# A pipelined attention and expert layer: split expert table, one product for scores and first layer, new instruction orders

**Profile.** How to read it: one execution, slowest core, us unless ns; L and a number is a source line. 1 busy time by engine, 2 the same in 40 slices (tenths; PEclk the granted TensorE clock), 3 DMA queues, 4 the chain that set the end, 5 groups by cost and what they waited for, 6 DMA issues and landing times.

```text
span 1919.0 us, 63488 instructions
## 1 busy us (share of the span) xinstructions
PE 1836.4 (96%) x25286; PEld 1489.1 (78%) x25286; DVE 1629.5 (85%) x4120; ACT 1237.6 (64%) x2514; POOL 1065.0 (56%) x775
## 2 busy tenths in 40 slices
PE   4899999999999999999999999999999999999974
PEld 3688888878888887887888888788888878878762
DVE  5577888888888899888889888888988988898765
ACT  2566676666667666666766666666666676666642
POOL 0455565565565566556556655655655565565522
PEclk7899999999999999999999999999999999999985
DMA  4011122122112112112211211221121121122121
GB/s 145 9 26 37 41 46 46 40 42 44 39 44 44 37 42 44 44 38 46 42 38 44 44 44 38 41 45 40 44 44 39 40 44 44 38 47 43 44 48 28
DMA packets 337972, 83.09 MB, mean 43 GB/s; under 512 B 277007, under 2 KB 336879, under 8 KB 337903
## 3 DMA queue, kind: packets, MB, share of 16 engines
q1 hardware_dynamic: 337902, 82.12, 19.6%
HBM read 48.51 MB, written 33.55 MB: 43 GB/s over the span
## 4 chain that ended last, share of the span: by engine, by line
PE 93%; DVE 4%; POOL 1%; ACT 1%; issue 1%; SPq 0%; DMA 0%; POOLq 0%; ACTq 0%; DVEq 0%
PE pa L439 29%; PE ps L518 6%; PE pa L446 6%; PE pb L418 6%; PE ps L505 6%; PE ps L469 5%; PE ps L476 4%; PE pc L652 3%; PE pc L538 3%; PE pa L418 3%; PE ps L562 3%; PE pb L425 3%; PE pb L610 3%; PE pb L513 2%; PE ps L520 2%; PE pb L430 2%
## 5 line engine op out<-in xcount | busy, mean ns | idle before, releaser
L1106 POOL TENSOR_TENSOR yve<-ymv,eps 128x1 f32<-128x1 f32 x64 | 12.1, 190 | 547.3 <-DVE ymv L1007 547.3
L439 PE MATMUL pa<-wq,xnTs 128*128 128x512 f32 x768 | 213.4, 414 | 0.0
L439 PE MATMUL pa<-wv,y 128*128 128x512 f32 x768 | 210.4, 410 | 1.9 <-ACT kn L782 0.3
L439 PE MATMUL pa<-wk,y 128*128 128x512 f32 x768 | 211.8, 411 | 0.0
L1098 POOL TENSOR_TENSOR rn<-nrg,mhalf 128x16 f32<-128x16 f32 x64 | 203.4, 3177 | 4.2 <-DVE nrg L1055 3.7
L1086 POOL TENSOR_TENSOR rn<-nrg,mhalf 128x16 f32<-128x16 f32 x64 | 186.6, 2915 | 17.7 <-DVE nrg L1033 11.6
L439 PEld LDWEIGHTS pa<-wv,y 128*128 128x128 f32 x768 | 134.8, 188 | 32.3 <-issue 5.4
L1091 POOL TENSOR_TENSOR bd<-vm,pick 128x1024 f32<-128x1024 f32 x64 | 121.9, 1905 | 65.3 <-PE pc L652 61.5
L439 PEld LDWEIGHTS pa<-wq,xnTs 128*128 128x128 f32 x768 | 137.4, 192 | 24.9 <-ACT kcat L736 0.3
L439 PEld LDWEIGHTS pa<-wk,y 128*128 128x128 f32 x768 | 134.7, 188 | 27.8
L1103 POOL TENSOR_TENSOR pr<-pr,rden 128x1056 f32<-128x1056 f32 x64 | 135.9, 2123 | 2.9 <-DVE rden L927 2.9
(11 more groups left out here) (222 smaller groups left out, 5206.1 us busy)
## 6 DMA issues: line engine op xcount, KB each, us to landing
xT<-in_xT SPq DMA_DIRECT2D x64, 128.0 KB, 2.4
x<-in_x SPq DMA_DIRECT2D x64, 128.0 KB, 2.1
x1d<-x SPq DMA_DIRECT2D x64, 128.0 KB, 1.7
kxdr<-kxn SPq DMA_DIRECT2D x64, 128.0 KB, 1.7
vm<-kxdr SPq DMA_DIRECT2D x128, 64.0 KB, 2.8
odr<-o SPq DMA_DIRECT2D x256, 32.0 KB, 2.0
on<-odr SPq DMA_DIRECT2D x64, 128.0 KB, 2.1
xb<-x1d SPq DMA_DIRECT2D x64, 128.0 KB, 2.1
```

The lines of the kernel that those rows point to most:

```text
L439: last = mm(bank, part(lhs(a_, k)), part(rhs(b_, k)), start=(n == 0), stop=(n == 3 * CK - 1))
```

**Old kernel.**

| | before |
|---|---|
| median of 3 runs | 1917.88 us |
| profiled execution: time / span | 1920.77 us / 1919.0 us |
| mean granted TensorE clock | 0.977 |
| TensorE busy | 1836.4 us, 96% |
| VectorE busy | 1629.5 us, 85% |
| ScalarE busy | 1237.6 us, 64% |
| GpSimd busy | 1065.0 us, 56% |
| chain that ended last | TensorE 93%, VectorE 4%, GpSimd 1%, ScalarE 1% |

**Task.**

```python
# branch 1: modulated linear layer, then causal attention with 16 heads of 64 and 2 null keys
y  = clip(((x * style) @ W.T) * demod + bias, -256, 256)
q  = l2norm(layernorm(y) @ Wq) * q_scale          # per head
k  = l2norm(y @ Wk) * k_scale;  v = y @ Wv        # null keys and values put in front
x1 = x + softmax(8 * q @ k.T + alibi + causal) @ v @ Wout
# branch 2: modulated linear, mixing of the 64 positions' heads by a small attention, modulated linear
kx = modulated_linear(x1, k_w) + k_b
o  = softmax(scores of kx against itself, 16 heads of 16 values) @ kx
z  = modulated_linear(o, o_w) + o_b
# expert layer on z
gate of 8 clusters and of 64 tiles: calibrate(z @ signatures.T);  e = best tile of the best cluster
h    = gelu(z @ compress_w1 + b1);  comp = tanh(h @ compress_w2 + b2)        # 256 -> 64 -> 2
mag  = relu(comp @ w1[e] + b1[e]) @ w2[e] + b2[e]                            # grid of 16
yy   = z + mag * directions[e] * scale
out  = x1 + layernorm(yy) * gamma + beta
```

**Modification.** Four things are changed. The expert table is split into a high and a low fp32r part, and the gather becomes two fp32r products that add up in PSUM (322 columns each, one of them padding). The scores (72 columns) and the first layer (64 columns, before taken transposed in a product of its own) become one product of 136 columns; the hidden layer is then transposed on TensorE once for two tiles, and the second layer is one product for two tiles. The stages lie up to two steps further apart: the pipeline has 11 steps behind the newest tile where it had 9. The order of the operations in the step is a new one on all five engines. The core of the diff, with the new order of TensorE cut to its calls:

```diff
-            first, last = 12, T - 2
+            first, last = 14, T - 2
...
-            for i in range(last, T + 9):
+            for i in range(last, T + 11):
...
 TensorE, gather:
-                    mm(pb[:, 0:GATH], ohT[:, :], gath[:, :], start=True, stop=True).then_inc(S("gathered"), 1)
+                    for a in range(2):
+                        last = mm(pb[:, 0:GATH + 1], part(ohT[:, :]), part(gath2[:, a, :]), start=(a == 0), stop=(a == 1))
+                    last.then_inc(S("gathered"), 1)
 TensorE, scores and first layer:
-                    for k in range(CK):
-                        mm(pb[:, C:C + NS], zT[:, k, :], wsc[:, k, 0:NS],
-                           start=(k == 0), stop=(k == CK - 1), skip_group_check=True)
-                    for k in range(CK):
-                        last = mm(pb[0:CH, C + P:C + 2 * P], wsc[:, k, NS:NS + CH], zT[:, k, :],
-                                  start=(k == 0), stop=(k == CK - 1), skip_group_check=True)
+                    for k in range(CK):
+                        last = mm(pb[:, C:C + NS + CH], zT[:, k, :], wsc[:, k, :],
+                                  start=(k == 0), stop=(k == CK - 1), skip_group_check=True)
...
+                    if p == 1:
+                        nc.tensor.transpose(pb[:, C:C + P], hidn[:, :, :].rearrange("p u h -> p (u h)"), ident[:, :])
 TensorE, second layer (every second step):
-                        for u in range(2):
-                            mm(pb[:, C + P + 2 * u:C + P + 2 * u + 2], hT[:, u, :], w2b[:, :], start=True, stop=True)
+                        mm(pb[:, C + P:C + P + 4], hT[:, :], w2b[:, :], start=True, stop=True)
 ScalarE:
-                    fn(hT[0:CH, 1 - p, :], pb[0:CH, C + P:C + 2 * P], ACT.Identity, bias=b1[:, :])
-                        fn(hT[0:CH, :, :], hT[0:CH, :, :], ACT.Gelu)
+                    fn(hidn[:, p, :], pb[:, C + NS:C + NS + CH], ACT.Copy)
+                        fn(hT[:, :], pb[:, C:C + P], ACT.Gelu, bias=b1[:, :])
-                        fn(comp[:, :, :], pb[:, C + P:C + P + 4].rearrange("p (u o) -> p u o", u=2), ACT.Tanh)
+                        for o in range(2):
+                            fn(comp[:, :, o], pb[:, C + P:C + P + 4].rearrange("p (u o) -> p o u", o=2)[:, o, :], ACT.Tanh,
+                               bias=b2[:, o:o + 1])
 GpSimd, order of a step (tile behind the newest in brackets):
-  q pow [2], spread vbd [5], xb+beta [9], k pow and kn*rn [2], pr*rden [3], y rsqrt [9], rstd [0], yn*gamma and res [9]
+  yn*gamma [11], rstd [1], pr*rden [4], y rsqrt and xb+beta [10], res [11], spread vbd [6], q pow, k pow and kn*rn [2]
 TensorE, start of a step:
-  v0 [2], zT [7], transposes of vm [5], v1 [2], first half of Wout [4], scores [7], second half of Wout [4], ...
+  second half of Wout [5], scores [8], q0 and q1 [2], transposes of x1 [5], mixing scores [6], transposes of pr [4], ...
```

More of the change, by code:

```diff
@@ L335, in step @@
             def step(i, p):
[L336 to L347, removed]
+                t2, t4, t5, t6, t7, t10, t11 = i - 2, i - 4, i - 5, i - 6, i - 7, i - 10, i - 11
                 if live(i, 0):
@@ L359, in step @@
[L359 to L362, removed]
+                    wait(sp, "kx_out", t6, 16)
                     for u in range(2):
                         sp.dma_start(vm[u * DH:(u + 1) * DH, p, :].rearrange("p (g d) -> p g d", d=DM),
-                                     kxdr[bass.ds(t4, 1), u * L:(u + 1) * L, :].rearrange(
+                                     kxdr[bass.ds(t6, 1), u * L:(u + 1) * L, :].rearrange(
@@ new lines, in step @@
+                    for c in range(QG):
+                        first = (c % 2) * L + (c // 2) * DP
+                        sp.dma_start(odr[bass.ds(t7, 1), first:first + DP, :].rearrange("o k (h d) -> (o h) k d", h=H),
+                                     o2[c * DP:c * DP + H, :, :, :].rearrange("h y q d -> h (y q) d")).then_inc(S("o2_out"), 16)
+                if live(i, 4):
+                    if live(i, 6):
+                        wait_dma(sp, "x1_out", t6, p)
+                    sp.dma_start(x1[:, p, :], plain(x_t, t4)).then_inc(D("x_in", p), 16)
@@ new lines, in step @@
+                if live(i, 7):
+                    wait(sp, "o2_out", t7, 64)
+                    sp.dma_start(on2[:, 1 - p, :], plain(odr, t7)).then_inc(D("on2_in", 1 - p), 16)
+                if live(i, 5):
+                    wait(sp, "kxn_done", t5)
+                    sp.dma_start(plain(kxdr, t5), kxn[:, :]).then_inc(S("kx_out"), 16)
+                if live(i, 11):
+                    wait(sp, "res_done", t11)
+                    sp.dma_start(plain(out_t, t11), res[:, 1 - p, :]).then_inc(D("out", 1 - p), 16)
@@ L374, in _ @@
+                if live(i, 5):
+                    sp.dma_start(plain(x1d, t5), x1[:, 1 - p, :]).then_inc(D("x1_out", 1 - p), 16)
             pipeline(sp, step)
@@ L479, in step @@
             def step(i, p):
[L480 to L488, removed]
-                if live(i, 5):
[L490 to L508, removed]
-                    for k in range(CK):
-                        mm(pb[:, C:C + NS], zT[:, k, :], wsc[:, k, 0:NS],
-                           start=(k == 0), stop=(k == CK - 1), skip_group_check=True)
-                    for k in range(CK):
-                        last = mm(pb[0:CH, C + P:C + 2 * P], wsc[:, k, NS:NS + CH], zT[:, k, :],
-                                  start=(k == 0), stop=(k == CK - 1), skip_group_check=True)
-                    last.then_inc(S("score_mm"), 1)
-                if live(i, 4):
+                t1, t2, t3, t4, t5, t6, t7, t8, t9 = i - 1, i - 2, i - 3, i - 4, i - 5, i - 6, i - 7, i - 8, i - 9
+                if live(i, 5):
                     for r in range(4, HP):
@@ L522, in step @@
                     last.then_inc(S("out_mm"), 1)
-                if live(i, 2):
-                    wait(pe, "qn_done", t2)
-                    wait(pe, "v0_done", t2)
-                    four(pa[:, 0, :], qn, 0).then_inc(S("qT0_mm"), 1)
-                if live(i, 5):
[L528 to L532, removed]
+                if live(i, 8):
+                    wait(pe, "zT_done", t8)
+                    from_T(two(pb, 0), zT)
+                    for k in range(CK):
+                        last = mm(pb[:, C:C + NS + CH], zT[:, k, :], wsc[:, k, :],
+                                  start=(k == 0), stop=(k == CK - 1), skip_group_check=True)
+                    last.then_inc(S("score_mm"), 1)
+                if live(i, 3):
+                    wait(pe, "kcat0_done", t3)
+                if live(i, 2):
+                    wait(pe, "xnT_parts", t2)
+                    project(pa[:, 0, :], lambda a, k: xnTs[:, p, a, k, :],
+                            lambda a, k: wq[:, a, k, 0 * 512:1 * 512]).then_inc(S("q0_mm"), 1)
+                    project(pa[:, 1, :], lambda a, k: xnTs[:, p, a, k, :],
+                            lambda a, k: wq[:, a, k, 1 * 512:2 * 512]).then_inc(S("q1_mm"), 1)
+                if live(i, 6):
+                    wait(pe, "mask_done", t6)
+                if live(i, 8):
+                    wait(pe, "scores_done", t8)
+                if live(i, 5):
+                    wait(pe, "x1_done", t5)
+                    to_T(two(pb, 0), x1[:, 1 - p, :]).then_inc(S("x1T"), 1)
+                if live(i, 6):
                     for g in range(G):
@@ L542, in step @@
                 if live(i, 4):
[L543 to L560, removed]
+                    wait(pe, "pn_done", t4)
                     for r in range(HP):
@@ L564, in step @@
                                         ident[:, :]).then_inc(S("pT_mm"), 1)
[L565 to L573, removed]
-                if live(i, 5):
-                    wait(pe, "sT_done", t5)
+                if live(i, 5):
+                    wait(pe, "xm2_done", t5)
+                if live(i, 7):
+                    wait_dma(pe, "on2_in", t7, 1 - p)
+                    to_T(two(pb, 0), on2[:, 1 - p, :]).then_inc(S("omT"), 1)
+                if live(i, 2):
+                    wait(pe, "q1_raw", t2)
+                    project(pa[:, 1, :], lambda a, k: y3f[:, p, a, k, 0:P],
+                            lambda a, k: wk[:, a, k, 1 * 512:2 * 512]).then_inc(S("k1_mm"), 1)
+                if live(i, 6):
+                    wait(pe, "sT_done", t6)
                     for q in range(QG):
@@ L596, in step @@
-                if live(i, 3):
+                    wait(pe, "xn_done", t1)
+                    to_T(two(pa[:, 2, :], 0), xn).then_inc(S("xnT_mm"), 1)
+                if live(i, 7):
+                    wait(pe, "om_done", t7)
+                if live(i, 5):
+                    linear_T(two(pb, C), wk2, xm2).then_inc(S("kxT_mm"), 1)
+                if live(i, 4):
+                    wait(pe, "pT_done", t4)
+                if live(i, 2):
+                    project(pa[:, 0, :], lambda a, k: y3f[:, p, a, k, 0:P],
```

(197 more changed lines are left out.)

496 lines of the change are left out of this document (199 added, 297 removed).

**Estimate beforehand.** The prediction took TensorE to bound the steady loop. Of 64 us saved it counted three quarters, 48 us, less 8 for the drain: 1878 us, shaded to 1872 for VectorE's relief, range 1840 to 1908.

**After the run.** Change in run time: -0.29%.

The changed kernel takes 1912.43 us (median of 7 runs, 1911.57 to 1914.28); beside it the kernel before took 1917.88 us (7 runs). The ratio is 0.9971, with a 95% interval of 0.996 to 0.9983: faster by 0.3%. The profiled execution took 1913.33 us, with a span of 1911.5 us.

What follows compares the result with a forecast made beforehand.

Steps and rivals of the forecast that it cites:

- TensorE bounds the loop, and a microsecond taken from it counts until VectorE binds: Steady loop: TensorE busy 497.71 of 500 us, so each microsecond taken from it counts once per tile, 64 times.
- The room up to VectorE: Steady loop: period falls from near 27.7 to 26.7 us, while VectorE's busy share of 0.895 is already 24.8 us.
- TensorE's saving of 1.0 us a tile, 64 us in all: TensorE's products in each tile: cheaper gather, scores and first layer save 1.0 us, at most to about 1854 us.
- Scores and first layer: TensorE's score and first-layer products: 1.2 us a tile becomes about 0.65, 0.58 us saved.
- the gather: Expert gather on TensorE: 0.78 us a tile becomes two fp32r products of about 0.17 us each, 0.43 us saved.
- Three quarters of the saving would come, and more by VectorE's relief: Whole loop: 48 us of TensorE's saving arrives; VectorE operations freed from GpSimd's delays shade the forecast from 1878 to 1872 us.
- Two more steps cost about 8 us at the end: End of the kernel: the pipeline two steps deeper adds two drain steps, about 8 us.
- The strongest way to the other side: Loop: TensorE waits about 1.3 us a tile on VectorE or ScalarE; with the drain, near 1935 us; slower 0.12.

**Why the prediction was wrong.**

The forecast was 1872 us with a range of 1840 to 1908; 1912.4 us was measured, 0.3% faster than before. The direction was right, the size was not, and the time lies outside the range. Of the 40 us between forecast and measurement about 27 were lost in the loop and about 12 at the end.

- **TensorE bounds the loop, and a microsecond taken from it counts until VectorE binds.** The first half held in the kernel before: TensorE was busy 497.7 of 500 us and had 93% of the chain that ended last. The second came at once: in the changed kernel a loop through VectorE and TensorE binds. TensorE waits in it, and leaving out a third of the q projections (TensorE 16 of 500 us less busy) took the time only from 1912.4 to 1911.0 us. The room up to VectorE was also taken a little too large: the period before was 28.13 us, not 27.7, so VectorE's busy share of 0.895 was 25.2 us a tile and not 24.8.
- **TensorE's saving of 1.0 us a tile, 64 us in all.** It was 49 us (1836.4 to 1787.3 busy). Scores and first layer came as estimated, from about 1.21 to 0.63 us a tile. The term that was mis-sized is the gather: it was costed by columns from the projections at 0.17 us for each fp32r product, and each took 0.28 us, so the gather saved 0.23 us a tile instead of 0.43.
- **Three quarters of the saving would come, and more by VectorE's relief.** This step failed, and it decided the outcome. The prediction saw that VectorE's operations were held up by GpSimd's large products and that the new order might return some of that or move it; it then counted on a return, 48 us from TensorE's saving and 6 from VectorE. The delay was moved, and increased: VectorE's busy time rose from 1629.5 to 1694.3 us. Two operations of 128 columns that took 0.29 us each took 2.04 and 1.88 us, each ending with a product on GpSimd, while two others fell from about 1.0 to 0.42 and 0.17 us. The period of a tile fell by 0.49 us (28.13 to 27.64), which puts the last tile's first layer norm 27 us earlier, where 54 had been counted.
- **Two more steps cost about 8 us at the end.** From the last tile's first layer norm, which now lies one step later in the pipeline, to the end it took 155.8 us before, over 9 further steps, and 175.5 us after, over 10. Both are about 17.5 us a step: the one further step cost 20 us, not 4. The other extra step lies in the filling and cost nothing that the start shows (the first layer norm starts at 44.3 us, before 44.5).
- **The strongest way to the other side**, TensorE waiting on VectorE, was the right mechanism at a smaller size: TensorE's idle share of the loop went from 0.5% to 1.9%, which is about 0.5 us a tile and not 1.3. Its time was also added up too low: 0.3 us a tile more than saved, over 64 tiles, and 8 us at the end give 1945 us and not 1935.

The sum by measurement: 27 us gained in the loop, 20 us lost at the end, which is the 7.5 us between the two profiled spans.

The main cause of the small gain is that the loop runs through VectorE, and that two VectorE operations stand in it where GpSimd's large products run. In the changed kernel, cutting one of these products, the spread of the mixing's values `vm`, from 1024 to 16 columns brought the VectorE operation beside it from 1.88 to 0.29 us and the kernel from 1912.4 to 1865.0 us (0.9721 of the kernel before, 0.9702 to 0.974). That the wait, and not GpSimd's own time, did this is read from the trace, where other engines wait 7.3 us for GpSimd in the whole execution, and was not tried apart. Freeing that one operation is not the end of it: with the q projections cut as well the kernel still took 1862.4 us, with the other long operation in the loop. The other parts agree: the new orders with the old gather, and with scores and first layer as two products, took 1935.1 us. The new products in the old orders took 1920.5 us, after the start of TensorE's loop had been moved back to where it was. There the period fell from 27.5 to 26.4 us in every second step and rose from 28.8 to 29.9 us in the others, where VectorE waited 2.5 us for an exponential of ScalarE behind the Gelu. Both kernels are slower than the 1917.9 us of the kernel before. The longer end is shown by the traces alone, not by a kernel of its own.

**What to carry to other kernels.**

Where two engines are both nearly full (here 96% and 85%) and hand work to each other each tile, cost the loop that goes through both, not the busier engine: look for the wait that ends last on each, and add up what lies between. When an order is laid anew, list beside each large GpSimd product the VectorE operation that runs with it, and let it be one that reads PSUM or reduces, the kinds that kept their length here. Price a deeper pipeline by the measured length of the last steps, here 17.5 us for each that is added behind the last tile.

**What the runs showed of the hardware.**

A VectorE operation of 128 columns from SBUF to SBUF took 0.29 us alone and up to 2.04 us beside a GpSimd product, while a reduction of 1056 columns (1.25 us) and a product that reads PSUM (1.12 us) ran beside one at their usual length.

Where a loop's instructions lie mattered by 8%. The kernel with the new products in the old orders took 2071.8 us: TensorE stood 4.6 us once a turn, and 4.36 MB of instructions were fetched where the kernel before fetched 0.82 MB. With 21 transposes put ahead of the loop, which move its start by 42 instructions, the fetches fell to 0.82 MB and the time to 1920.5 us. The stop also cost clock: the granted clock was 0.50 for the next 6 us, in which six products of 512 columns took 2.92 us, where six such products just before the stop took 1.66. The Trainium skill, "Runtime: NRT & Kernel Launch", section "Instruction fetch mechanics", says that instructions are refilled in blocks of 16 KiB and that a taken branch can force a fetch before the engine goes on. The packets agree in size (4.36 MB in 266, 16.4 KB each); in the kernel before no instruction packets arrived between 700 and 1300 us although the loop turned some ten times, so there a turn of the loop forced no fetch.

An fp32r product of 322 columns with 64 rows took 0.28 us of TensorE's busy time, in the new orders and in the old ones, as long as one of 512 columns with 128 rows (0.27 us).
